# One program for layer norm, routing, experts and attention 0, with the first routing weights spread by TensorE

## The diff under test

The four programs become one, in which each engine goes on as soon as its own semaphores allow. In it

- the input comes in four parts with a semaphore each, and the statistics of a part begin when it is there; the experts' first weights follow the input directly, and the constants of attention 0 and of layer 1 are loaded behind the first routing weights;
- the router's products are interleaved with the turns of the normalised input, and the first unit's gate and up stand ahead of the chunk mixtures; the lower parts of the first experts and of the input are formed by VectorE in place of GpSimd;
- the running count of ties is one scan over all tokens, segmented by a factor of 0 at each token's first expert, in place of five doubling steps;
- the weights of units 0 and 1 are spread over the partitions by a matmul with a 0/1 selection and read from PSUM; those of the other units still go by DRAM;
- the compressed keys are finished between the first units of the experts;
- head 0's weights of attention 0 are loaded and split during the last expert group, and its projections begin as soon as the banks of the experts' sums are read; the gate is turned between them, and ScalarE makes all four of its copies, where VectorE made two.

```diff
-        def layer_norm(tag, XN, XNT, with_loads):
...
-        def route(tag, XN, XNT, LG, e0, E, K, compress):
...
-                    while step < E:
-                        v.tensor_copy(buf(dst)[:, :, 0:step], buf(src)[:, :, 0:step])
-                        sel(v.tensor_tensor(buf(dst)[:, :, step:E], buf(src)[:, :, step:E],
-                                            buf(src)[:, :, 0:E - step], ALU.add))
...
+                    sel(v.tensor_tensor_scan(LG0[:, 4, :], LG0[:, 3, :], LG0[:, 2, :], 0.0, ALU.mult, ALU.add))
...
             @block.sync
             def _(sp):
+                x_rows = din["x"].rearrange("(t p) d -> p t d", p=P)
+                for j in range(4):
+                    sp.dma_start(X[:, 2 * j:2 * j + 2, :], x_rows[:, 2 * j:2 * j + 2, :]).then_inc(x_part[j], 16)
+                sp.dma_start(ID[:], din["ident"]).then_inc(ident_loaded, 16)
+                load_experts(sp, 0, 0)
...
+                load_experts(sp, 1, 1)
+                sp.wait_ge(r_copied, 2)
+                sp.dma_start(wt_dram, WT[:]).then_inc(r_stored, 16)
+                sp.wait_ge(r_stored, 16)
...
+                load(sp, MASKS[:].bitcast(U16), din["mask0"])
...
+                load(sp, WO0[:], din["wo0"].rearrange("(h p) n -> p h n", p=P))
+                sp.wait_ge(consts, 16 * loads["n"])
+                with sp.Fori(2, GROUPS0 - 1, 2) as g:
...
             @block.tensor
             def _(pe):
+                def spread(n):
+                    pe.wait_ge(r_copied, n + 1)
+                    nc.tensor.matmul(PS[:, B_WX[n], :], SELW, WT[:, n * 512:(n + 1) * 512],
+                                     start=True, stop=True).then_inc(wx_wide, 1)
+
+                def head():
+                    pe.wait_ge(ident_loaded, 16)
+                    turn_xn(0)
+                    turn_xn(1)
+                    pe.wait_ge(router_loaded, 16)
+                    for t in range(2, T):
+                        turn_xn(t)
+                        logits(t - 2)
+                    logits(T - 2)
+                    logits(T - 1)
+                    pe.wait_ge(c_logit, 1)
+                    nc.tensor.transpose(PS[0:T, B_C, 0:P], CCOL, ID[:]).then_inc(c_row, 1)
+                    pe.wait_ge(w_split, 1)
+                    pe.wait_ge(x_split, 1)
+                    gate_up(0, 0, 0, 0)
+                    gate_up(0, 0, 0, 1)
+                    pe.wait_ge(c_share, 1)
+                    nc.tensor.transpose(PS[:, B_C, 0:T], CROW, ID[0:T, 0:T]).then_inc(c_back, 1)
+                    pe.wait_ge(c_wide, 1)
+                    mix(0)
+                    mix(1)
+                    pe.wait_ge(r_ready, 1)
+                    turn_w(0)
+                    turn_w(1)
+                    pe.wait_ge(units_set, 2)
+                    spread(0)
+                    spread(1)
...
+                    for q in range(2, UN):
+                        gate_up(0, 0, q, 0)
+                        gate_up(0, 0, q, 1)
+                        if q == 3:
+                            pe.wait_ge(c_key, 1)
+                            nc.tensor.transpose(PS[:, B_C, 0:C0], CKE[0:C0, 0:HD0], ID[0:C0, 0:C0]).then_inc(c_turn, 1)
+                            pe.wait_ge(c_set, 1)
+                        down(q - 2, 0, (q - 2) // 2, q % 2, q < 4)
...
+                    if isinstance(h, int) and h == 0 and t < 2:
+                        pe.wait_ge(y_gated, KT * t + 1)
...
+                        if isinstance(i, int) and i == 0 and t in (2, 4):
+                            turn_gate(t // 2 - 1)
...
+            @block.scalar
+            def _(act):
...
+                        if q == 2 and last:
+                            upper_head(0, 0)
...
             @block.vector
             def _(dve):
+                def unit_weights(g, p, q):
+                    if isinstance(g, int) and g == 0 and q < 2:
+                        dve.wait_ge(wx_wide, q + 1)
+                        return PS[:, B_WX[q], :]
...
+                        if isinstance(g, int) and g == 0 and q == 0:
+                            chunk_keys(0)
+                        if q or not isinstance(g, int) or g:
+                            lower_units(v - 1, 1 - n)
+                        if isinstance(g, int) and g == 0 and q in (1, 2):
+                            chunk_keys(q)
+                        if q == 3 and last:
+                            lower_head(0, 0)
```

More of the change, by code:

```diff
@@ L417, in build @@
                 r = end
+        first_pieces = sum(c == 0 for c, _r, _end, _e in pieces)
         def load_experts(sp, g, p):
@@ L476, in build, with pick, each_token @@
         w0_upper, w0_split, biased0 = sem("w0_upper"), sem("w0_split"), sem("biased0")
-        WX_COLS = WX.rearrange("p s c n -> p (s c n)")
-        XNT0 = WX_COLS[:, 4096:4096 + KT * S].rearrange("p (k n) -> p k n", k=KT)
-        LG0 = WX_COLS[:, T * D:T * D + 7 * T * E0].rearrange("p (b n) -> p b n", b=7)
-        XN0 = WX_COLS[:, 0:T * D].rearrange("p (t n) -> p t n", t=T)
-        layer_norm("ln0", XN0, XNT0, True)
-        route("r0", XN0, XNT0, LG0, 0, E0, TOP0, True)
+        XN0 = G[:]
+        XNT0 = WX[:, 1, 1:CH, :]
+        LG0 = BIG[:, H0 * S - 7 * T * E0:].rearrange("p (b n) -> p b n", b=7)
+        x_part, ident_loaded, router_loaded = [sem(f"x_part{j}_loaded") for j in range(4)], sem("ident_loaded"), sem("router_loaded")
+        c_load, ln_link, xn_ready, xn_turned, xn_copied = sem("c_load"), sem("ln0_link"), sem("xn0_ready"), sem("xn0_turned"), sem("xn0_copied")
+        x_upper, x_split, segments, units_set = sem("x0_upper"), sem("x0_split"), sem("segments"), sem("units_set")
+        r_logits, r_link, r_shifted, r_exp, r_ready = sem("r0_logits"), sem("r0_link"), sem("r0_shifted"), sem("r0_exp"), sem("r0_ready")
+        r_turned, r_copied, r_stored, wx_wide = sem("r0_turned"), sem("r0_copied"), sem("r0_stored"), sem("wx_wide")
+        c_logit, c_link, c_row, c_max, c_exp, c_share = sem("c_logit"), sem("c_link"), sem("c_row"), sem("c_max"), sem("c_exp"), sem("c_share")
+        c_back, c_wide, c_mix, c_ent, c_kv, c_key, c_turn, c_set = [sem("c_" + x) for x in ("back", "wide", "mix", "ent", "kv", "key", "turn", "set")]
+        W0 = E0 + 1
+        LOGITS0 = PS[:, 0, 0:T * W0].rearrange("p (t e) -> p t e", e=W0)
+        B_C = 3
+        B_WX = (2, 1)
+        def pick(i):
+            return LG0[:, i, :].rearrange("p (t e) -> p t e", e=E0)
+        def each_token(col):
+            return col.unsqueeze(2).to_broadcast([P, T, E0])
         g_done, u_done, g_used = sem("moe_gate_done"), sem("moe_up_done"), sem("moe_silu_done")
@@ new lines, in _ @@
+                sp.dma_start(CHK[:], din["chunk"]).then_inc(c_load, 16)
+                sp.dma_start(CW[:], din["cw"].rearrange("(k p) e -> p k e", p=P)).then_inc(c_load, 16)
+                sp.dma_start(CKB[0:C0, :], din["cb"].partition_broadcast(C0)).then_inc(c_load, 16)
+                sp.dma_start(CKN[0:C0, :], din["kn"].partition_broadcast(C0)).then_inc(c_load, 16)
+                sp.dma_start(CCO[0:C0, :], din["cos_e"]).then_inc(c_load, 16)
+                sp.dma_start(CSI[0:C0, :], din["sin_e"]).then_inc(c_load, 16)
@@ new lines, in _, with step @@
+                load_experts(sp, 1, 1)
+                sp.wait_ge(r_copied, 2)
+                sp.dma_start(wt_dram, WT[:]).then_inc(r_stored, 16)
+                sp.wait_ge(r_stored, 16)
+                def step(g, p):
+                    if not isinstance(g, int):
+                        sp.wait_ge(w_split, g - 1)
+                        load_experts(sp, g, p)
+                        sp.wait_ge(h_ready, UN * (g - 1))
+                    elif g == 1:
+                        sp.wait_ge(x_split, 2)
+                    for c, a, b, e in pieces[first_pieces if isinstance(g, int) and g == 0 else 0:]:
+                        sp.dma_start(WX[a:b, p, c, :],
+                                     wt_dram[bass.ds(g * EG + e, 1), :].to_broadcast([b - a, S])
+                                     ).then_inc(wx_loaded[p], 16)
@@ new lines, in _ @@
+                step(0, 0)
+                step(1, 1)
+                sp.dma_start(tcos, din["cos0"].rearrange("(t p) d -> p t d", p=P)).then_inc(tab_loaded, 16)
+                sp.dma_start(tsin, din["sin0"].rearrange("(t p) d -> p t d", p=P)).then_inc(tab_loaded, 16)
+                sp.dma_start(wn[:, 0, :], din["qn"].partition_broadcast(P)).then_inc(tab_loaded, 16)
+                sp.dma_start(wn[:, 1, :], din["kn"].partition_broadcast(P)).then_inc(tab_loaded, 16)
+                load(sp, IDB[:].bitcast(U16), din["ident_b"])
@@ L728, in load_sink @@
+                load_head(sp, 0, 0)
                 def load_sink(h, p):
@@ L743, in _, with down @@
             def _(pe):
+                def down(v, p, c, n, first):
+                    pe.wait_ge(h_split, v + 1)
+                    end = isinstance(v, int) and v >= GROUPS0 * UN - 2
+                    for k in range(KT):
```

(164 more changed lines are left out.)

658 lines of the change are left out of this document (232 added, 426 removed).

## What the kernel has to compute

```python
xn = _layernorm(x)                                    # [1024, 256]
# experts: 32 of inner width 96, the best 4 of each token
probs = softmax(xn @ router_w.T); rw, sel = top_k(probs, 4); rw = rw / rw.sum(-1)
for e in range(32):
    w_tok = where(sel == e, rw, 0).sum(-1)
    out += w_tok[:, None] * ((silu(xn @ gate_w[e].T) * (xn @ up_w[e].T)) @ down_w[e].T)
# attention 0: 16 heads of 128, a window of 128 tokens, and 64 compressed chunks of 16 tokens
w = softmax((xn @ Wc + bc).reshape(64, 16))           # weights inside a chunk
entries = einsum('cr,crh->ch', w, xn.reshape(64, 16, 256))
ck = rope(rmsnorm(entries @ Wk + bk, kn_w)); cv = entries @ Wv + bv
```

## Where the time went without the edit

| what | before |
|---|---|
| median of 3 runs | 1404.46 us |
| profiled execution, its own time | 1405.7 us |
| span of its trace | 1404.0 us |
| granted TensorE clock, mean | 0.985 |
| TensorE busy | 1323.0 us (94%) |
| VectorE busy | 956.3 us (68%) |
| ScalarE busy | 721.3 us (51%) |
| GpSimd busy | 511.1 us (36%) |

### Its profile

One profiled execution on the slowest core, in us unless ns is written; L12 is line 12 of the kernel. 1 busy time (PEld: TensorE's weight loads), 2 busy tenths in 40 slices (PEclk: granted clock), 3 DMA queues, 4 the chain that ended last, 5 costly groups with the idle time before them and its releaser, 6 DMA issues. The chain is left out here.

```text
span 1404.0 us, 25205 instructions
## 1 busy us (share of the span) xinstructions
PE 1323.0 (94%) x6627; PEld 1026.4 (73%) x6627; DVE 956.3 (68%) x2587; ACT 721.3 (51%) x1947; POOL 511.1 (36%) x1114
## 2 busy tenths in 40 slices
PE   4899999799999999989989999999999999999999
PEld 4678888699999999968756666665656566666577
DVE  4575555588888888852566878686777768686411
ACT  2233333388888888870035554645464555546410
POOL 2151311477777777730111223232313222231130
PEclk9999999999999999999989999999999999999999
DMA  6644340100110101001000010101010010101100
GB/s 200 154 114 123 91 128 0 46 24 18 34 30 20 34 17 34 0 1 48 4 11 8 16 33 10 41 9 35 16 33 16 9 34 16 33 16 39 54 27 19
DMA packets 48787, 55.93 MB, mean 40 GB/s; under 512 B 17736, under 2 KB 43424, under 8 KB 48704
## 3 DMA queue, kind: packets, MB, share of 16 engines
q1 hardware_dynamic: 48704, 55.04, 13.9%
HBM read 53.45 MB, written 1.31 MB: 39 GB/s over the span
## 5 line engine op out<-in xcount | busy, mean ns | idle before, releaser
L1772 ACT ACTIVATE PT<-PS 128x512 f32<-128x512 f32 (+3 forms) x384 | 185.6, 490 | 231.8 <-PE PS L1275 228.6
L1308 PE MATMUL PS<-PT,V 128*65 128x512 f32 (+3 forms) x768 | 290.7, 487 | 8.8 <-ACT ROWS L1782 6.2
L1915 POOL TENSOR_SCALAR_AFFINE_SELECT PT<-PT 128x128 f32<-128x128 f32 x256 | 88.3, 352 | 356.3 <-ACT PT L1772 355.2
L1535 DVE CUSTOM_DVE_ANT_0 PS<-PS,MASKW 128x128 f32<-128x128 f32 (+3 forms) x256 | 126.1, 496 | 89.9 <-PE PS L1289 68.3
L1273 PE MATMUL PS<-QH,KHL 128*128 128x512 f32 (+3 forms) x384 | 182.7, 476 | 0.0
L1308 PEld LDWEIGHTS PS<-PT,V 128*65 128x65 f32 x768 | 98.2, 137 | 96.7 <-issue 46.8
L1289 PE MATMUL PS<-KHL,QH 128*128 128x512 f32 (+3 forms) x384 | 139.1, 364 | 7.8 <-DVE MN L1535 5.0
L1275 PE MATMUL PS<-QL,KEYS 65*128 65x512 f32 (+3 forms) x384 | 133.7, 349 | 0.0
L1903 POOL TENSOR_TENSOR TMP<-RAW,T 128x160 f32<-128x160 f32 x128 | 68.0, 553 | 151.3 <-DVE RAW L1551 95.8
L750 PE MATMUL PS<-WRH,XH 128*128 128x384 f32 x256 | 114.3, 446 | 5.1 <-DVE WRL L833 2.9
L1539 DVE TENSOR_REDUCE MN<-PS 128x1 f32<-128x512 f32 x128 | 87.5, 684 | 31.7 <-PE PS L1289 31.7
(11 more groups left out here) (251 smaller groups left out, 3334.4 us busy)
## 6 DMA issues: line engine op xcount, KB each, us to landing
WR<-in_w SPq DMA_DIRECT2D x24, 384.0 KB, 3.3
ROWS<-reciprocals SPq DMA_DIRECT2D x32, 256.0 KB, 3.5
BIG<-routing_weights SPq DMA_DIRECT2D x16, 384.0 KB, 5.3
BR<-in_b SPq DMA_DIRECT2D x24, 192.0 KB, 3.2
BIG<-routing_weights SPq DMA_DIRECT2D x16, 256.0 KB, 4.8
BIG<-in_gate_t SPq DMA_DIRECT2D x8, 384.0 KB, 5.8
BIG<-in_up_t SPq DMA_DIRECT2D x8, 384.0 KB, 6.4
BIG<-in_down_t SPq DMA_DIRECT2D x8, 384.0 KB, 6.8
```

The source lines that it names most:

```text
L1308: ins = nc.tensor.matmul(PS[0:HD1 + 1, B_O, first - half * 512:512], V1[:, p, j, :], PT[:, at:at + w], start=(j == 0), stop=end)
L1535: v.tensor_tensor_reduce(out=bank, in0=bank, in1=MASKW[:, 512 - w:512], scale=-1.0, scalar=-FAR, op0=ALU.add, op1=ALU.min, accum_out=dst). ...
L1772: nc.scalar.activation(PT[:, at:at + w], PS[:, B_ST + c % 3, 0:w], ACT.Exp).then_inc(expd, 1)
L1915: g_.affine_select(out=x, in_=x, pattern=[[1, P]], compare_op=ALU.is_ge, fill=zero, base=0, channel_multiplier=-1).then_inc(kept, 1)
```

## Timing with the edit

Run time went down by 1.1%.

The changed kernel takes 1388.92 us (median of 4 runs, 1388.52 to 1390.64), beside 1403.82 us for the kernel before in the same comparison (4 runs, 1400.45 to 1404.55): a ratio of 0.9893 with a 95% interval of 0.9882 to 0.9905, 14.9 us less.

A forecast was written before the change was run, and what follows sets the result against it. The prediction took TensorE to wait for chains of other engines at the start and at the handover to attention. Sum: 1404.5 - 9 - 4 = about 1391 us, with 1384 to 1399 us eight times in ten.

The forecast's parts named there:

- the weights' time: Program start: one scan replaces the 7.0 us tie chain, statistics about 1.5 us earlier; routing weights ready near 34 us.
- The first down product: Expert stage start: after the keys' chain (4 us) and second unit on VectorE, near 49.5 us, 10 us earlier.
- The spread: Before VectorE's first product: turning, copying and spreading two units of weights takes about 3 us; product near 41 us.
- The key copy: Early expert stage: the key copy now holds up the second down product; 1 us taken off the gain.
- The handover: Experts to attention: projection no longer waits for block's end and weight split, nor need matmuls start at low clock; 4 us.
- The other side: Rival: moved loads hold back third group's experts, two units and mixtures run at low clock; 13 us lost, 1405 us.

## Afterwards

### Why the prediction was right

The forecast was 1391 us, 1384 to 1399, and 13 us gained: 9 at the head of the program and 4 at the handover to attention. Measured were 1388.92 us and 14.9 us; in the traces 10.65 us were gained when the experts ended and 4.2 us at the handover.

**The main cause.** TensorE starts adding up the experts' down products 10.3 us earlier (49.41 us, not 59.75), and goes from them to attention without a gap (0.23 us, not 5.33). With the weights by DRAM behind a rearranged VectorE, the doubling beside a busy GpSimd, unit 0's gate and up late and the handover in turn all put back, the kernel took 1399.09 us: these parts carry 10.2 of the 14.9 us; in the traces, up to attention's first turn of rotated queries (258.60 us, 266.41 with the parts put back, 273.47 before), they carry 7.8 of 14.9. No single one carries the head: taken back alone, the doubling beside a busy GpSimd cost 5.9 us, unit 0's gate and up 3.2 us, and the spread, with the compressed keys' chain ahead of the wait, 1.3 us, which is not clear of noise. The rest, 3.5 us against 1402.56 us for the kernel before, is what stayed in that run, the single program, the input in four parts and the order of the loads. In its trace the router's logits were there 2.8 us earlier than before the change (23.15 and 25.92 us), and the way from the final weights through DRAM to the first product took 13.5 us and not 15.6; which of the three brings this was not tried.

**Where the weights' time came from: right in size, wrong in cause.** The routing weights were forecast near 34 us and were final at 33.34. The forecast credited nearly all of the 7.0 us of the tie chain to the scan, and 1.5 us to the input in four parts, with which the logits came 2.2 us earlier (23.75 and 25.92 us). With five doubling steps in place of the scan the kernel took 1390.67 us, 1.7 us more, and the steps took 3.4 us. The slow part of them had been three copies of 1.61 to 1.71 us that take 0.17 to 0.23 us when GpSimd is idle: they had waited for GpSimd, which was splitting the experts' weights. The change gave that split to VectorE. It was not free there: the router's last product ends near 22.3 us, and VectorE, which has been splitting the input since 21.34 us, takes up the logits at 23.62 us. With GpSimd given such subtractions again beside the doubling, copies took 1.19 to 1.34 us, and the kernel 1394.77 us. The Trainium skill has this in "SBUF — State Buffer", section "SBUF: two separate sides": VectorE, for some of its instructions, and GpSimd share one pair of ports by an exclusive lock, held for a whole instruction by whichever starts first. The traces agree: the copies end within 0.1 us of GpSimd's instructions. So two things each shorten this chain, fewer instructions that wait for GpSimd, and a GpSimd that does nothing meanwhile; with the scan kept, the busy GpSimd made the chain 1.4 us longer by two products that waited, and the kernel took 1388.81 us. What it costs there stays open, since in that trace an earlier rise of TensorE's clock gave back as much.

**The first down product: right in time, partly by luck.** The weights were to wait for the chunk mixtures, 7.00 us and ending at 37.5 us, and 3 us of turning and spreading were to bring the first product near 41 us. The mixtures took 4.66 us and ended at 34.5, the spread took 3.78 us of matmuls, and the product came at 38.30 us, 2.7 us early. From there the forecast let VectorE set the pace, with the compressed keys' chain and the second unit, 8.5 us in all; it took 11.1 us, and TensorE set it: it was busy for all 19.53 us from 29.88 to 49.41 us, at a mean granted clock of 0.65, while VectorE had its last factor ready at 48.22 us. The two errors cancel, and the first down product came at 49.41 us where 49.5 was forecast.

**The spread.** It is worth little by itself: with the DRAM way back, and VectorE doing the keys meanwhile, the kernel took 1390.2 us, but 1396.45 us with the keys' chain left behind the later product. The spread is worth 1 to 4 us or 5 to 8, by the order of the work around it (the whole times give 1.3 and 7.5 us, attention's first turn 3.7 and 8.1).

**The key copy.** 1 us was taken off for the second down product, which waits for the compressed keys' copy. The trace has 0.32 us of idle time there.

**The handover.** 4 us were forecast, from the 5.3 us between the gate's turn and the first projection less the turns. From the experts' end to attention's first turn of rotated queries it took 24.37 us before and 20.15 now; with the old order put back in the one program, 24.11 us, and 1392.12 us in all. With that order and all the rest put back too, it took 22.54 us: there TensorE kept its full clock behind the same wait. So 2.4 us are the order, the split of head 0's weights during the experts and the gate's turns between projections; 1.6 us are the low clock behind the wait, which the forecast had named; and 0.3 us are the end of a program. The low clock does not come behind each such wait: it came in two of three traces.

**The other side.** The constants' loads of about 3 MB in the experts' stage could have held back the third group. TensorE was busy for 177.92 of the 178 us from 60 to 238 us. The low clock for the first two units, the other half of that rival, did come: their matmuls followed one another after 0.43 us until 28.8 us and again until 45.8 us, not 0.23. The gain came all the same, since the first unit had run so before the change too (0.43 us apart from 48 to 52 us).

### What to carry to other kernels

When a short VectorE instruction takes several times its usual time, look at what GpSimd runs in that moment before counting instructions: here moving GpSimd's work away did more for the chain than the cleverer scan did beside an idle GpSimd. A round trip through DRAM is only as dear as what the waiting engine leaves undone meanwhile; putting independent work ahead of the wait took the kernel from 1396.45 to 1390.2 us. Where several cures meet on one chain, undo them singly and together, since their single costs need not add up. And when a predicted time is met, look at what sets it: here the first down product came at the forecast moment, but TensorE set it and not VectorE.

### What the runs showed of the hardware

The level of TensorE's clock early in the program can't be read from the page's clock alone. The windows of the changed kernel (stretch, length, TensorE busy, clock, DMA):

```profile
25.00:26.00 1.00, 1.00 (x4) 1.00 0.00 0
...
31.00:32.00 1.00, 1.00 (x11) 1.00 0.06 16
32.00:33.00 1.00, 1.00 (x9) 0.74 0.00 0
33.00:34.00 1.00, 1.00 (x7) 0.50 0.00 0
...
45.00:46.00 1.00, 1.00 (x4) 0.50 1.15 262
46.00:47.00 1.00, 1.00 (x6) 0.93 0.94 238
```

From 33 to 45.8 us the granted clock is 0.50 (1.2 GHz) and a 128x512 matmul follows the one before after 0.43 us; from 47 us it is 1.00 and 0.23 us. But from 24 to 28.8 us the page gives 1.00 too, and unit 0's matmuls follow one another after 0.43 us. Behind them, 32 mixture matmuls took 4.66 us, and 7.00 us with unit 0's put late, behind an idle TensorE. The fall at 32 to 33 us came in the mixtures, with matmuls of 8 columns; the rise near 46 us came in unit 1's matmuls of 512 columns. "TensorE: Matmul & The Clock Gate" in the Trainium skill, section "Part 1: The HAM clock gate", tells of these two levels and calls the lower one the default, and the spacing at 24 us agrees with that better than the page of the profile does.

Nor does one wait always bring one clock. Behind 2.58 us in which TensorE waited for head 0's split weights, with the old order of the handover put back, the granted clock fell to 0.50 for some 3 us in one trace and stayed at 1.00 in another; from the experts' end to attention's first turn that made 24.11 and 22.54 us.

VectorE's time depends on what GpSimd runs: a copy of 128x128 took 0.23 us alone and 1.71 us beside GpSimd, and a product of two 128x256 tiles 0.42 and 1.57 us.
